# A three-stage block on eight cores: staggered projection units in four banks, a second, turned copy of the context, another order of loads, and sums in PSUM

## The edit

The context is also given in turned form (`ctx_t`) and loaded as `THT`, beside the unturned one; the turning on TensorE and its copies are gone, and `WqT` and `Wk` lie in the last four slots of the weight pieces. The order of the loads is another. The projections run in 27 steps over four banks: in step s, unit s does its first group, unit s-1 its second, and so on, so that one unit starts and one ends in each step; scores, softmax, context products, zero points, weight loads and the parts of the feed-forward quantisation are put at steps in place of groups. The first four zero points (and the others) are on VectorE. After the output projection the two scaled sums stay apart (`OT`, `OU`), and TensorE adds the residual and both of them in PSUM by products with the identity; the statistics and the norm read that bank, and ScalarE copies it to `X`. Sizes and names that follow from this are left out below.

```diff
-        ths = a.at
-        WqT, Wk = a.take([KC, D]), a.take([KC, D])
-        a.at = ths + QB * KC * (KEYS + 1)
-        THT = [a.take([QB, KC, KEYS + 1]), Space(region, ths, a.at).take([QB, KC, KEYS + 1])]
+        WqT, Wk = (WR[:, k:k + 2].rearrange("p s c -> p (s c)").bitcast(F32).rearrange("p (k d) -> p k d", k=KC)
+                   for k in (SLOTS - 4, SLOTS - 2))
+        THT = a.take([B, KC, KEYS])
...
+        OU = a.take([KC, TOK])
...
-        BANKS = 3
+        PROJECT_BANK = (0, 1, 2, 7)
+        BANKS = len(PROJECT_BANK)
...
-        GROUPS = UNITS // BANKS
-        def units(grp):
-            return range(BANKS * grp, BANKS * grp + BANKS)
+        ot_even, ot_odd = sem("ot_even"), [sem(f"ot_odd{n}") for n in ("01", "23")]
...
+        STEPS = UNITS + KC - 1
+        def units(s):
+            return range(max(s - KC + 1, 0), min(s + 1, UNITS))
...
-        V_BANK = 1 % BANKS
+        V_BANK = 3
...
-        PAIR_ROUNDS = 2 * KC
-        SCORES_ROUND = (13, 13)
-        CONTEXT_ROUND = ((19, 19), (21, 21))
-        HIGH_ROUND = (20, 22)
...
+        PAIR_STEPS = UNITS // PAIRS
+        TURN_V_STEP, SCORES_STEP, TURN_KEY_STEP = 8, 10, 7
+        SOFTMAX_1_STEP, EXP_STEP, SOFTMAX_2_STEP = 12, 13, 14
+        CONTEXT_STEP, HIGH_STEP, LOW_STEP = (16, 19), (17, 20), (18, 21)
+        RESIDUAL_HEAD = 27
...
-        SOFTMAX_1_HEAD, EXP_HEAD, SOFTMAX_2_HEAD = {5: 3}, {0: 2, 7: 3}, {1: 2, 8: 3}
-        POINT_GROUP = {0: (5,), 1: (6,), 2: (7, 8), 3: (9,), 4: (10,), 5: (11,), 6: (12, 13), 7: (14,)}
-        LOAD_GROUP = {1: (8,), 2: (9, 10), 3: (11,), 4: (12,), 5: (13,), 6: (14, 15), 7: (16, 17)}
+        SOFTMAX_1_HEAD, EXP_HEAD, SOFTMAX_2_HEAD = {5: 3}, {7: 3}, {8: 3}
+        POINT_STEP = {2: 4, 5: 5, 8: 6, 10: 7, 12: 8, 14: 9, 16: 10, 18: 11, 21: 12, 23: 13, 25: 14}
+        LOAD_UNIT = {2: 6, 4: 7, **{2 * i - 10: i for i in range(SLOTS, 17)}, 23: 17}
...
+            def load_keys(b):
+                sp.dma_start(THT[:, b], ctx_t[b]).then_inc(keys_in[b // QB], 16)
...
+            sp.dma_start(WqT, wq_t.rearrange("(k p) d -> p k d", p=P)).then_inc(wq_in, 16)
             load_ff(0)
-            sp.dma_start(WqT, wq_t.rearrange("(k p) d -> p k d", p=P)).then_inc(wq_in, 16)
             sp.dma_start(bqS, bq).then_inc(bias_in, 16)
             sp.dma_start(bkS, bk).then_inc(bias_in, 16)
-            sp.dma_start(LT, last_keys_t).then_inc(last_in, 16)
+            sp.dma_start(Wk, wk.rearrange("(k p) d -> p k d", p=P)).then_inc(wk_in, 16)
+            load_ff(1)
+            for b in range(B):
+                load_keys(b)
+            sp.dma_start(SQ[:], s_qkv).then_inc(scales_in, 16)
+            sp.dma_start(SO[:], s_o).then_inc(scales_in, 16)
             sp.dma_start(CL[0:B], ctx[:, KH * P, :]).then_inc(last_in, 16)
-            load_ff(1)
-            sp.dma_start(Wk, wk.rearrange("(k p) d -> p k d", p=P)).then_inc(wk_in, 16)
-            for b in range(2):
+            for b in range(QB):
                 load_ctx(b)
             load_ff(2)
-            for b in range(2, QB):
-                load_ctx(b)
             load_ff(3)
             for b in range(QB, B):
                 load_ctx(b)
-            sp.dma_start(SQ[:], s_qkv).then_inc(scales_in, 16)
-            sp.dma_start(SO[:], s_o).then_inc(scales_in, 16)
+            sp.wait_ge(piece_in[3], 16)
...
                                    start=(k == 0), stop=(k == KC - 1))
                 mm.then_inc(qt_done, 1)
-            def turn_ctx(b):
-                pe.wait_ge(ctx_in[b], 16)
-                if b == 3:
-                    pe.wait_ge(qp_ready, KC)
-                wait(pe, tht_ready, b - 1)
-                for k in range(KC):
-                    for h in range(KH):
-                        at = k % 2 * KH * P + h * P
-                        mm = pe.transpose(ps[:, turn_bank(b) + k // 2, at:at + P], CN[:, b, h, k * P:(k + 1) * P], ident)
-                mm.then_inc(tr_done, 1)
...
             def scores_x(T):
-                pe.wait_ge(tht_ready, QB * T + QB)
-                pe.wait_ge(last_put, T + 1)
+                pe.wait_ge(keys_in[T], 16 * QB)
                 pe.wait_ge(qp_ready, KC)
                 for k in range(KC):
                     for j in range(QB):
                         mm = pe.matmul(ps[S * j:S * (j + 1), SX_BANK[T], 0:KEYS], QP[:, k, T * P + S * j:T * P + S * (j + 1)],
-                                       THT[T][:, j, k, 0:KEYS], start=(k == 0), stop=(k == KC - 1))
+                                       THT[:, QB * T + j, k], start=(k == 0), stop=(k == KC - 1))
...
                 pe.wait_ge(pt_ready, T + 1)
                 pe.wait_ge(qb_ready, 1)
-                pe.wait_ge(last_in, 32)
+                pe.wait_ge(last_in, 16)
+                for j in range(QB):
+                    pe.wait_ge(ctx_in[QB * T + j], 16)
...
                 pe.wait_ge(x1n_ready, T + 1)
                 turn_tokens(T, 4 + T, XN, l2_tr)
-            for b in range(2, B):
-                turn_ctx(b)
-                if b == QB:
-                    scores_x(0)
+            scores_x(0)
+            scores_x(1)
             turn_p(0)
-            scores_x(1)
             attend(0)
...
-            for grp in range(GROUPS):
-                p, half = divmod(grp, 2)
-                for g in range(KC):
-                    for u in units(grp):
-                        project(u, g)
-                    for pair in range(PAIRS):
-                        since = KC * grp + g - PAIR_ROUNDS * pair
+            for s in range(STEPS):
+                for u in units(s):
+                    project(u, s - u)
+                for pair in range(PAIRS):
+                    since = s - PAIR_STEPS * pair
+                    if since == TURN_V_STEP:
+                        turn_v(pair)
+                    if since == SCORES_STEP:
                         for q in range(NT):
-                            if SCORES_ROUND[q] == since:
-                                scores(pair, [q])
-                        for r in range(ROUNDS):
-                            for kv in range(2):
-                                if CONTEXT_ROUND[r][kv] == since:
-                                    context(pair, r, [kv])
-                    if half == 1 and g == 2:
-                        turn_v(p)
+                            scores(pair, [q])
+                    if since in CONTEXT_STEP:
+                        for kv in range(2):
+                            context(pair, CONTEXT_STEP.index(since), [kv])
...
-                        if bank == 7:
-                            pe.wait_ge(v_ready, PAIRS)
...
+                if h == RESIDUAL_HEAD:
+                    for T in range(NT):
+                        pe.matmul(ps[:, 5 + T], ident, X[:, T], start=True, stop=False, skip_group_check=True)
                 output(h)
+            def add_turned(T, src, last):
+                for n in range(KC):
+                    if last:
+                        pe.wait_ge(ot_odd[n // 2], n % 2 + 1)
+                    else:
+                        pe.wait_ge(ot_even, n + 1)
+                    mm = pe.matmul(ps[:, 5 + T, n * P:(n + 1) * P], src[:, n, T * P:(T + 1) * P], ident,
+                                   start=False, stop=last, skip_group_check=True)
+                return mm
             for T in range(NT):
-                for n in range(KC):
-                    pe.wait_ge(ot_ready, n + 1)
-                    mm = pe.transpose(ps[:, 5 + T, n * P:(n + 1) * P], OT[:, n, T * P:(T + 1) * P], ident)
-                mm.then_inc(x2_tr, 1)
+                add_turned(T, OT, False)
+            for T in range(NT):
+                add_turned(T, OU, True).then_inc(x2_tr, 1)
...
             ff_scales(0)
-            put_last(0)
             ff_floor(0)
             ff_rounded(0)
             ff_capped(0)
             ff_last(0)
-            put_last(1)
-            ff_scales(1)
+            ratios()
             v.wait_ge(qb_done, 1)
             v.tensor_copy(qb, ps[:, QB_BANK, 400:400 + NT]).then_inc(qb_ready, 1)
             softmax_x(0)
             finish_x(0)
-            ratios()
             softmax_x(1)
             finish_x(1)
-            ff_floor(1)
+            ff_scales(1)
             residual_x(0)
-            ln_apply(2, 0, x1n_ready)
-            ff_rounded(1)
+            ln_apply(2, 0, X[:, 0], x1n_ready)
             residual_x(1)
             x1_low(0)
-            ln_apply(3, 1, x1n_ready)
+            ln_apply(3, 1, X[:, 1], x1n_ready)
+            zero_point(0)
             x1_low(1)
-            zero_point(4)
+            zero_point(1)
+            ff_floor(1)
+            zero_point(2)
+            zero_point(3)
...
-            def rope_group(grp):
-                for u in units(grp):
-                    if kind(u)[0] != "v":
-                        rope_products(u)
-            for grp in range(GROUPS):
-                p, half = divmod(grp, 2)
-                if grp >= 1:
-                    rope_group(grp - 1)
```

(177 more changed lines are left out.)

66 lines of the change are left out of this document (18 added, 48 removed).

## What the kernel has to compute

```python
x = x + xattn(layernorm(x), ctx, Wq, bq, Wk, bk)     # x (64, 32, 512), ctx (64, 257, 512)
x = x + attn(layernorm(x), 4-bit weights and scales)
x = x + ffn(layernorm(x), w_gate, w_up, w_down)

def xattn(text, features, Wq, bq, Wk, bk):
    Q, K = text @ Wq.T + bq, features @ Wk.T + bk
    return softmax(Q @ K.T / sqrt(512)) @ features

def attn(h, ...):                    # 32 query heads, 8 key/value heads, 128 wide
    w = (qw - 8) * repeat(scales, 128, axis=0)      # each of q, k, v, o
    q, k, v = rope(h @ w_q), rope(h @ w_k), h @ w_v
    return softmax(causal(q @ k.T / sqrt(128))) @ v @ w_o

def ffn(x, w_gate, w_up, w_down):    # 512 -> 1376 -> 512
    # _mx_linear: inputs rounded to 6-bit, weights to 4-bit floats, a shared exponent for 32 elements
    inter = silu(_mx_linear(x, w_gate)) * _mx_linear(x, w_up)
    return _mx_linear(inter, w_down)
```

## Baseline

| | before |
|---|---|
| time, median of 3 | 261.05 us (259.13 to 261.71) |
| time of the profiled execution | 257.95 us |
| its span on the slowest core | 256.2 us |
| spans of the 8 cores | 251.2 to 256.2 us |
| busy: PE, DVE, ACT, POOL | 193.0, 194.9, 166.5, 25.2 us |
| read from HBM, over the span | 36.78 MB, 146 GB/s |
| granted TensorE clock, by core | 0.81 to 0.899 |

### One profiled run, no edit

One profiled execution on the slowest core, in us unless ns is written; L12 is line 12 of the kernel. 1 busy time (PEld: TensorE's weight loads), 2 busy tenths in 40 slices (PEclk: granted clock), 3 DMA queues, 4 the chain that ended last, 5 costly groups with the idle time before them and its releaser, 6 DMA issues.

```text
span 256.2 us, 4340 instructions; the slowest of 8 cores (251.2 to 256.2 us)
## 1 busy us (share of the span) xinstructions
PE 193.0 (75%) x1670; PEld 124.8 (49%) x1670; DVE 194.9 (76%) x325; ACT 166.5 (65%) x373; POOL 25.2 (10%) x40
## 2 busy tenths in 40 slices
PE   0398999884777977987797949739967868719954
PEld 0276897321543534834573528527835546503422
DVE  1329734979708999899669990999795999787993
ACT  2322465673599999799979870962699968701431
POOL 0200003013000010000001010100000000001770
PEclk9999888865578886888888885775899999956999
DMA  6999995978981398522732662170599401400002
GB/s 164 278 316 326 328 326 112 150 127 166 241 147 22 63 216 171 87 43 54 219 79 43 124 117 52 25 139 3 107 194 190 76 3 32 82 3 0 0 0 82
DMA packets 26579, 31.41 MB, mean 123 GB/s; under 512 B 18488, under 2 KB 18872, under 8 KB 26560
## 3 DMA queue, kind: packets, MB, share of 16 engines
q1 hardware_dynamic: 23680, 20.66, 31.0%
q0 software_dynamic: 2880, 10.49, 24.3%
HBM read 36.78 MB, written 0.52 MB: 146 GB/s over the span
## 4 chain that ended last, share of the span: by engine, by line
PE 32%; DVE 31%; ACT 21%; issue 8%; DMA 4%; POOL 1%; SPq 1%; POOLq 1%; DVEq 0%; ACTq 0%
ACT ps L1079 9%; PE ps L492 5%; PE ps L514 5%; DMA region<-wq_t 4%; PE ps L566 4%; PE ps L407 4%; PE ps L426 3%; PE ps L528 3%; ACT region L1094 3%; DVE region L828 3%; DVE region L870 3%; PE ps L599 2%; DVE FI L705 2%; ACT ps L1143 2%; ACT FT L1012 2%
## 5 line engine op out<-in xcount | busy, mean ns | idle before, releaser
L492 PE MATMUL ps<-lnT,WR 128*128 128x256 f16 x384 | 65.5, 319 | 12.0 <-ACT ps L1079 4.9
L1079 ACT ACTIVATE ps<-ps,RQ 128x256 f32<-128x256 f32 x144 | 56.5, 575 | 15.3 <-PE ps L492 15.1
L492 PEld LDWEIGHTS ps<-lnT,WR 128*128 128x128 f16 x384 | 37.1, 110 | 39.3 <-ACT ps L1079 19.3
L566 PE MATMUL ps<-region,WR 128*128 128x256 f16 x256 | 34.2, 280 | 9.9 <-DVE ps L909 4.1
L1143 ACT ACTIVATE ps<-ps,RO 128x256 f32<-128x256 f32 x90 | 35.0, 571 | 7.4 <-PE ps L566 7.1
L566 PEld LDWEIGHTS ps<-region,WR 128*128 128x128 f16 x256 | 23.4, 99 | 20.1 <-issue 15.3
L1193 POOL DMA_DIRECT2D WR<-pieces x20 | 11.2, 563 | 126.2 <-PE ps L492 94.3
L1012 ACT ACTIVATE FT<-FA 128x1408 bf16<-128x1408 bf16 x12 | 17.9, 1494 | 4.3 <-DMA FA<-ff 4.3
L828 DVE TENSOR_TENSOR region<-region,CT 128x512 f32<-128x512 f32 x32 | 19.9, 684 | 0.0
L1094 ACT ACTIVATE region<-ps,SQ 128x256 f32<-128x256 f32 x48 | 19.8, 668 | 0.0
L665 DVE TENSOR_SCALAR FM<-FT 128x2816 uint16<-128x2816 uint16 x6 | 5.3, 889 | 18.4 <-ACT FT L1012 18.4
(11 more groups left out here) (112 smaller groups left out, 298.0 us busy)
## 6 DMA issues: line engine op xcount, KB each, us to landing
WR<-pieces POOLq DMA_DIRECT2D x20, 512.0 KB, 7.3
FA<-ff SPq DMA_DIRECT2D x12, 704.0 KB, 11.4
region<-ctx SPq DMA_DIRECT2D x8, 512.0 KB, 15.7
region<-wq_t SPq DMA_DIRECT2D x1, 1024.0 KB, 10.8
region<-wk SPq DMA_DIRECT2D x1, 1024.0 KB, 13.7
X<-x SPq DMA_DIRECT2D x1, 512.0 KB, 4.4
out<-region SPq DMA_DIRECT2D x2, 256.0 KB, 2.1
region<-FM SPq DMA_TRANSPOSE x12, 4.0
```

Source lines behind the costliest of these rows:

```text
L492: mm = pe.matmul(ps[:, b, m * TOK:(m + 1) * TOK], w, lnT[:, z, g], start=(g == 0 and m == 0 and z == 0), stop=(z == 1), skip_group_check=True)
L566: mm = pe.matmul(ps[:, bank, n % 2 * TOK:(n % 2 + 1) * TOK], w, CX[:, z, h], start=(h < 2 and n % 2 == 0 and z == 0), stop=(z == 1), skip_ ...
L1079: ins = act.activation(at, at, ACT.Identity, scale=RQ[:, g, 2 * u + m:2 * u + m + 1])
```

## A guess before measuring

It took the load queue to bound the time to the first projection, then VectorE and ScalarE the projections, with waiting in turns. Minus 9, minus 5 and minus 1.5 sum to 261 - 15.5, or 245.5 us, range 238 to 257.

## Measured

New time over old: 1.0074, so slower.

The kernel after takes 260.66 us (median of 18 runs, 258.78 to 263.5), the kernel before in the same rounds 258.94 us (257.38 to 263.07): a ratio of 1.0074, interval 1.0046 to 1.0101. The change makes the kernel about 2 us slower; the forecast was 15.5 us faster.

What follows compares the result with a forecast made beforehand.

Steps and rivals of the forecast that it cites:

- Up to the first projection the load queue sets the pace: Start to first projection at 66.36 us: loads bound it, a core moving 16.13 MB in 70 us.
- The first projection starts near 57 us, minus 9: Before the projections: 13.8 MB landed at 310 GB/s, then product, norm, turn and low part; start 66.36 to near 57.
- the 2 us for that product: Second attention product, after its loads land and before the residual: allowed 2 us.
- Staggering: 109 to 104 us, minus 5: Projections: one unit finished per step replaces bursts of three, cutting waiting in turns; 109 to 104 us.
- 3 us within its 5: Projections: VectorE takes on four zero points and one rounding, about 3 us of it inside this stage.
- behind what the attention needs: Load order: feed-forward and weight pieces are sent after the loads that the attention needs; no separate size given.
- 1 MB of pieces beside it: Loads before the second attention product: 1 MB of weight pieces lands beside about 13.8 MB.
- The output products keep their 45.7 us: Output products after the projections: unchanged at 45.7 us.
- The sums leave VectorE, minus 1.5: Behind the output products: VectorE sum (0.88 us) and residual add leave the chain, statistics order gives a little back; minus 1.5.
- The way in which it would end slower: Loads before the first projection: added 4.1 MB does not fit, start 72 us, time 267 us; slower by over 1%: 0.09.

## Afterwards

### Why the prediction was wrong

The main cause of the measured outcome is one line of the new order of loads: the queue that loads the feed-forward weights in twelve chunks waits until the fourth piece of the attention weights has landed. In the profiled execution that was at 68.15 us, chunk 4 then landed at 77.89 us, and ScalarE, which has the chunk in the third of 27 steps of the projections, stood still for 8.43 us, with TensorE waiting up to 9.8 us behind it. With that wait taken out and nothing else changed, the kernel took 254.42 us, a ratio to the kernel before of 0.9868 in place of 1.0074: 5.3 us. With the wait left in the load queue and only ScalarE's and VectorE's work on chunks 4 to 7 put one to three steps later, 3.3 us came back. So what turned a kernel that would be 1.3% faster into one 0.7% slower is a load held back behind a long one, and asked for early by an engine that works in order.

That is 5.3 us of a miss of 17.4 us (1.9 us slower in place of 15.5 us faster). Without the wait the kernel is 3.4 us faster than before, still 12 us short of the forecast. By the medians over the cores, the start of the first projection accounts for 5.6 us of that, the projections for 3.5, and the part behind the output products for 2.3 to 2.5, while the output products came out 1.6 us better; some 2 us stay open.

Step by step:

- **"Up to the first projection the load queue sets the pace."** The mean rate of 230 GB/s did not show that. On the slowest core of before, as on three others, the chain of waits holds no load between about 13 us and the first projection; it is TensorE's products and turns, then VectorE. It begins so (start, duration, what):

```profile
2.22 10.83 DMA region<-wq_t
13.09 9.19 PE ps L407 x32
```

  On the other four cores it does pass through loads. After the change the second attention product waits for its context load, 3.2 us on core 4 and 2.2 us on the slowest, so now the loads do set the time there.
- **"The first projection starts near 57 us, minus 9."** The start was 62.0 us (median of the cores, 65.4 before): minus 3.4. The time worked out for the loads held: the second attention product could begin at 50.98 us on core 4, and 50 had been worked out. It came from other parts: 14.4 MB had moved by then, 0.1 MB of it pieces, at a mean of 282 GB/s, where 14.8 MB, with 1 MB of pieces, at 310 GB/s and 2 us of start had been counted. The term that was mis-sized is the 2 us for that product. It took 5.7 us, from 50.98 to 56.66 us, where the residual starts; from there to the first projection it was 5.3 us against the 5.7 that the rows of before gave. The 2 us rested on no row. The same product took 3.1 us before for the first tile and 5.2 for the second.
- **Why it is slow.** The windows of core 4 over these products, after (first and second tile) and then before (likewise); the last columns are granted clock, DMA share and GB/s:

```profile
41.80:47.30 5.50, 5.44 (x19) 1.19 (x20) 1.29 (x4) 3.14 (x5) 0.00 (x0) 0.53 0.96 316
50.90:56.60 5.70, 5.62 (x19) 1.18 (x20) 1.81 (x5) 0.00 (x0) 0.56 (x1) 0.50 1.00 162
```

```profile
45.80:48.90 3.10, 3.07 (x22) 0.71 (x18) 2.54 (x6) 0.87 (x2) 0.00 (x0) 1.00 1.04 178
51.60:56.80 5.20, 5.19 (x19) 1.05 (x20) 4.42 (x8) 1.75 (x1) 1.79 (x3) 0.56 0.43 59
```

  The first tile's products ran at a granted clock of 1.00 (2.4 GHz) before and run at 0.53 (near 1.2 GHz) now. Before, TensorE turned context up to the moment of the first one; now it has little to do ahead of it (it is idle for 6.21 us until 40.4 us). But the second tile's product, which the forecast priced, ran at 0.56 before already. It took 5.2 us then and 5.7 us now, so of the 3.7 us by which the term was too small, 3.2 stood in the trace of before, and at most 0.5 us can be put down to the missing turns. The second tile has to wait for its context anyway (TensorE is idle for 3.22 us until 50.98), so the slower first tile did not delay it. No run put work back in front of these products.
- **"Staggering: 109 to 104 us, minus 5."** The stage went from 96.0 to 100.5 us (by the start of its first and last product; the 109 of the prediction ran on to a later piece of output products in the chain, at 175.56 us). Without the wait in the load queue it took 94.5 us: minus 1.5 in place of minus 5. That staggering saves waits in turns was right. With the staggered order undone, on the kernel without the wait, the time rose by 5.4 us, of which the stage shows 3.7 us; that run also moved other work and later weight loads back to their old places, so the number is that of the whole order. It has to be set against what the new kernel adds to the stage, which the prediction had at 3 us within its 5: groups with the new loads took 98.2 us against 96.0, with 3.3 us of VectorE waiting for pieces among it. The step that failed and that cost the most, 5.3 us, is that the prediction counted the loads that must land *before* the first projection, and put the feed-forward loads down as sent "behind what the attention needs", without asking when the first of them is needed. It is needed three steps in.
- **"1 MB of pieces beside it."** No piece to speak of came beside the context. GpSimd asks for the first one when a context load has landed, at about 48.4 us on core 4, and until 50.9 us the DMA engines are only half busy (share 0.51). The four pieces that the wait waits for are 2.1 MB as written, and their packets take more of the DMA engines than that. Over the whole run queue q0 took 24.2% of the 260.9 us for 10.49 MB, 6.0 us for each MB; q1 took 33.9% for 24.85 MB, 3.6 us. The clean stretches of core 4 show the same: from 50.9 to 56.6 us, in the second row above, only pieces are in flight, at 162 GB/s with a share of 1.00, where plain loads alone made 327 GB/s at 0.98 between 20 and 30 us. The pieces are converted on the way, from four bytes a weight to two. At 6.0 us a piece of 0.52 MB fills all engines for 3.1 us and four of them for 12.6 us; with two more asked for behind them, the fourth landed after 17.2 us. The chunk then took 9.7 us with pieces beside it: on core 1, from 68.2 to 77.9 us, q0 has 66.9% of the engines' time and q1 34.2%. The Trainium skill, "DMA: Bandwidth & Descriptors", section "Issuing engines are not separate DMA queues", says that transfers started by different engines run on the same 16 DMA engines and interleave. The trace agrees: these two shares add up to about 100%, and neither queue has the engines to itself.
- **"The output products keep their 45.7 us."** By the starts of products they went from 57.0 to 55.4 us. With the staggered order undone they took 58.7 us, so part of what it saves appears here. That less is left over from the projections is the likely reason; no run shows it.
- **"The sums leave VectorE, minus 1.5."** It was plus 0.8 to 1.0 us: 10.5 us from the last output product to the first gate product in place of 9.7 (9.5 taken core by core). The step counted what leaves VectorE and not what comes to TensorE. Here is the timeline of core 4, after and then before:

```profile
218.96 3.97 PE L577 MATMUL ps<-CT,region 128*128 128x128 f32 x32
219.16 0.88 DVE L925 TENSOR_SCALAR region<-ps,SO 128x256 f32<-128x256 f32 x2 [1.49 <-PE ps L555]
219.57 0.87 ACT L1116 ACTIVATE region<-ps,SO 128x256 f32<-128x256 f32 x2
...
222.08 0.70 DVE L651 BATCH_NORM_STATS2 small<-ps 128x6 f32<-128x512 f32 x1 [2.04 <-PE ps L577]
...
223.10 0.69 DVE L651 BATCH_NORM_STATS2 small<-ps 128x6 f32<-128x512 f32 x1
...
224.11 0.80 DVE L660 TENSOR_SCALAR XN<-ps,small 128x512 f32<-128x512 f32 x1
```

```profile
218.65 1.94 PE L581 MATMUL ps<-CT,region 128*128 128x128 f32 x8 [0.21 <-DVE region L934]
...
220.19 0.69 DVE L940 TENSOR_TENSOR X<-X,ps 128x512 f32<-128x512 f32 x1 [0.42 <-PE ps L581]
220.91 0.69 DVE L648 BATCH_NORM_STATS2 small<-X 128x6 f32<-128x512 f32 x1
...
222.69 0.55 DVE L657 TENSOR_SCALAR XN<-X,small 128x512 f32<-128x512 f32 x1 [0.68 <-POOL small L1189]
```

  Eight turns became sixteen float32 products with the identity, in 32 records, 3.97 us in place of 1.94. The norm reads PSUM in 0.80 us where it read SBUF in 0.55, and the second tile's statistics (223.10) now stand ahead of it. With this part alone put back, the kernel took 258.74 us, 0.8 us less by the ratios; with the wait in the load queue out as well, 252.23 us, 1.1 us less than with the wait out alone. Each of the two is within its uncertainty.
- **The way in which it would end slower.** The prediction named the added 4.1 MB as not fitting, at 267 us. They fitted: the first 62 us moved 254 GB/s, and the first projection started earlier than before, not later. The loss came from order, not from volume.

### What to carry to other kernels

For every load that a new order sends back, find the first instruction that waits for it on an engine that works in order, and set its landing (the issue, behind what it is made to wait for, plus the transfer at the rate of that stretch) against the time of that instruction. Count loads by what they take of the DMA engines in the page, not by the bytes they write. A step that is on the path has to be priced from the same step in the rows of before, at the clock that it had there. Work moved onto TensorE as float32 products with the identity has to be priced in records, not in instructions saved on VectorE.

### What the runs showed of the hardware that was not expected

The loads that convert on the way took 6.0 us of all DMA engines for a written MB over the run, the others 3.6 us, in one kernel; each alone in flight, they moved 162 and 327 GB/s with the engines full. TensorE's granted clock was 0.53 (near 1.2 GHz) for the first tile's attention products after 6.21 us of idle, and 1.00 for the same products right behind other work. ScalarE needs 2.27 us for six readings of 256 columns in a row and 0.82 us for two, so three separate pairs take 0.19 us more than one burst. The Trainium skill, "ScalarE: Activation LUTs", section "What ACT_TABLE_LOAD costs", says that instructions back to back overlap by about 93 ns. Two more overlaps in a burst of six than in three pairs are 0.19 us by that figure, an estimate, and the trace agrees. On core 4 the scaling of the banks keeps ScalarE busy for 57.9 us staggered and 55.6 us in groups, while its waits for products are 12.2 and 17.2 us: it pays 2.3 us in busy time and saves 5.0 in waits.
